# Reordering the first ten microseconds of a graph kernel: idle transposes, the splits of x and W2, and the first U product

**Profile.** The page is one execution under the profiler, slowest core; times in us unless marked ns, Lnnn a source line. Parts: engine busy times, 40 slices in busy tenths (PEclk is TensorE's granted clock), DMA queues, the critical chain, the costliest instruction groups (busy, mean ns, idle before and its releaser), DMA issues.

```text
span 408.7 us, 8113 instructions
## 1 busy us (share of the span) xinstructions
PE 395.1 (97%) x2491; PEld 352.5 (86%) x2491; DVE 334.8 (82%) x895; ACT 270.1 (66%) x555; POOL 307.0 (75%) x490
## 2 busy tenths in 40 slices
PE   7999999999999999999999999999999999999983
PEld 4888999888899999889989988999998889888772
DVE  3588888689888888888888889888888888887886
ACT  3657678476777667677766677776667677766541
POOL 1146687788888888888888888888888888876463
PEclk9999999999999999999999999999999999999998
DMA  7755455155545545545345455445445634321002
GB/s 187 140 90 107 79 114 112 33 113 115 92 92 94 113 91 106 116 87 121 82 104 94 104 111 113 91 94 115 77 106 107 116 68 92 63 56 37 26 27 77
DMA packets 157120, 38.44 MB, mean 94 GB/s; under 512 B 136211, under 2 KB 156820, under 8 KB 157078
## 3 DMA queue, kind: packets, MB, share of 16 engines
q1 hardware_dynamic: 156656, 37.67, 45.5%
q10 hardware_dynamic: 422, 0.27, 0.2%
HBM read 29.50 MB, written 8.41 MB: 93 GB/s over the span
## 4 chain that ended last, share of the span: by engine, by line
PE 83%; issue 4%; POOL 3%; POOLq 3%; ACT 3%; DVE 2%; DMA 1%; ACTq 0%
PE vh_ps L953 30%; PE go_ps L953 29%; PE u_ps L953 11%; PE e_ps L953 10%; PE ta_ps L961 4%; POOLq L279 1%; DMA wv<-in_L_gnn_Wv 1%; POOLq L277 1%; POOL xw L320 1%; POOL res L336 1%; ACT x L491 1%; ACT xw L429 0%; ACT z L419 0%; DVE score_scratch L624 0%; DVE et L722 0%
## 5 line engine op out<-in xcount | busy, mean ns | idle before, releaser
L468 ACT ACTIVATE xwx<-go_ps 128x256 f32<-128x256 f32 x60 | 23.1, 384 | 50.3 <-PE go_ps L953 50.1
L271 POOL TENSOR_TENSOR v_lo<-v,v_hi 128x512 fp32r<-128x512 f32 x30 | 39.0, 1301 | 18.3 <-ACT v_hi L396 18.2
L278 POOL TENSOR_TENSOR ln_rstd<-ln_var,minus_half 128x2 f32<-128x2 f32 x63 | 44.4, 704 | 9.0
L645 DVE BATCH_NORM_STATS2 bn<-y 128x6 f32<-128x256 f32 x126 | 47.1, 416 | 1.0
L320 POOL TENSOR_TENSOR xw<-xw,bias 128x512 f32<-128x512 f32 x32 | 41.8, 1305 | 3.7 <-ACT xw L429 3.7
L953 PE MATMUL vh_ps<-w_lo,xt_hi 128*128 128x512 f32 x128 | 43.4, 420 | 0.3 <-DVE v L801 0.3
L271 POOL TENSOR_TENSOR xt_lo<-xt,xt_hi 128x512 fp32r<-128x512 f32 x30 | 38.9, 1299 | 4.9 <-ACT xt_hi L396 4.9
L617 DVE TENSOR_TENSOR u_lo<-u_ps,u_hi 128x512 fp32r<-128x512 f32 x32 | 22.0, 687 | 24.9 <-ACT u_hi L396 24.9
L271 POOL TENSOR_TENSOR at_lo<-at,at_hi 128x512 fp32r<-128x512 f32 x31 | 40.2, 1297 | 1.8 <-ACT at_hi L396 1.8
L953 PE MATMUL vh_ps<-w_hi,xt_lo 128*128 128x512 f32 x128 | 40.2, 395 | 0.0
L953 PE MATMUL vh_ps<-w_hi,xt_hi 128*128 128x512 f32 x128 | 40.2, 394 | 0.0
(11 more groups left out here) (159 smaller groups left out, 1214.9 us busy)
## 6 DMA issues: line engine op xcount, KB each, us to landing
x<-in_x SPq DMA_DIRECT2D x32, 256.0 KB, 2.8
adjs<-in_adj SPq DMA_DIRECT2D x128, 64.0 KB, 3.2
result<-res SPq DMA_DIRECT2D x31, 256.0 KB, 3.8
xs<-in_x SPq DMA_DIRECT2D x120, 64.0 KB, 2.9
si_all<-si_rows SPq DMA_DIRECT2D x25, 128.0 KB, 4.0
wk<-in_L_gnn_Wk SPq DMA_DIRECT2D x3, 256.0 KB, 5.2
wcat<-in_L_gnn_W SPq DMA_DIRECT2D x1, 512.0 KB, 4.5
si_rows<-scores SPq DMA_DIRECT2D x25, 1.0 KB, 3.8
```

The lines of the kernel that those rows point to most:

```text
L271: nc.gpsimd.tensor_tensor(dst, src, hi.bitcast(f32), ALU.subtract).then_inc(finished, 1)
L278: nc.gpsimd.tensor_tensor(ln_rstd[:, layer], ln_var[:, layer], minus_half[:], ALU.pow)
L468: nc.scalar.activation(xwx[:, c % 2, b], go_bank(c)[:, b, D:2 * D], ACT.Copy)
L645: nc.vector.bn_stats(bn[:, b], y[:, b])
```

**Old kernel.**

| | us |
|---|---|
| time, median of 3 runs | 409.9 (408.84 to 409.91) |
| the profiled execution's time | 410.48 |
| its span | 408.7 |
| TensorE busy | 395.1 (97%) |
| VectorE busy | 334.8 (82%) |
| ScalarE busy | 270.1 (66%) |
| GpSimd busy | 307.0 (75%) |

**Computes.**

```python
Xw = X @ Wv + bv
sj, si = Xw @ aw[:d, 0], Xw @ aw[d:, 0]
e = leaky_relu(sj[:, None, :] + si[:, :, None] + ab[0], 0.2)
alpha = A * exp(e)
T = alpha / (sum(alpha, -1) + 1e-12)
H = X @ Wk[0] + bk[0] + (T @ X) @ Wk[1] + bk[1] + (T @ T @ X) @ Wk[2] + bk[2]
x = layernorm(x + relu(H))
agg = (adj @ x) / max(sum(adj, -1), 1e-6)
x = layernorm(x + relu(concat([x, agg]) @ W.T))
```

**Change tried.** TensorE makes twelve idle transposes ahead of everything, transposes x(0) before it repeats aw, and makes four instead of five idle transposes later. VectorE makes the low parts of x(0) and of W2 before the score columns. The first U is made in two passes: 256 columns as soon as the low part of W2 is there, and the two score columns, as six products for each half of the rows, when theirs is.

```diff
@@ VectorE
-            score_columns()
             low_first_xt(0)
             dve.wait_ge(a_w, W2)
             low(w2_lo[:, :, 0:D], wk[:, 2], w2_hi[:, :, 0:D], v_w)
+            score_columns()
             dve.wait_ge(a_w, W2_COLS)
             low(w2_lo[:, :, D:D + COLS], w2s[:], w2_hi[:, :, D:D + COLS], v_w)
@@ TensorE
+            def first_u_product():
+
+                pe.wait_ge(v_first, done(0))
+                pe.wait_ge(v_w, 1)
+                for b in range(NB):
+                    product(u_ps[:, b, 0:D], (xt_hi[:, 0], xt_lo[:, 0]), (w2_hi[:, :, 0:D], w2_lo[:, :, 0:D]), b)
+                pe.wait_ge(v_w, 2)
+                for b in range(NB):
+                    last = product(u_ps[:, b, D:D + COLS], (xt_hi[:, 0], xt_lo[:, 0]),
+                                   (w2_hi[:, :, D:D + COLS], w2_lo[:, :, D:D + COLS]), b)
+                last.then_inc(p_u, 1)
@@ TensorE's queue
             pe.wait_ge(g_ident, 1)
-            keep_clock(6)
+            keep_clock(12)
+            pe.wait_ge(s_x[0], 16)
+            transposed(first_banks[0], x[:, 0]).then_inc(p_xt, 1)
             pe.wait_ge(s_aw, 16)
             pe.wait_ge(g_row, 1)
             repeated(aw_ps, aw_row[:]).then_inc(p_aw, 1)
-            pe.wait_ge(s_x[0], 16)
-            transposed(first_banks[0], x[:, 0]).then_inc(p_xt, 1)
             pe.wait_ge(s_bv, 16)
             repeated(bv_ps, bv_row[:]).then_inc(p_bv, 1)
-            keep_clock(5)
-            pe.wait_ge(v_w, 2)
-            u_product(0)
+            keep_clock(4)
+            first_u_product()
```

**Outcome.** The edit cost 0.53% of the run time.

| | us |
|---|---|
| kernel before, median of 22 runs | 409.15 (408.74 to 410.04) |
| changed kernel, median of 22 runs | 410.13 (410.01 to 414.17) |
| ratio | 1.0053, 95% interval 1.0033 to 1.0073 |

The change makes the kernel slower by about half a per cent. The median hides the shape: 13 of the 22 runs lie at 410.0 to 410.3 us, one at 411.55, and eight at 412.9 to 414.2 us, while the runs of the kernel before fill 408.7 to 410.0 us without a gap. The profiled execution (413.32 us, span 411.5) is of the upper group.

The account below looks back on a forecast made before the run. The prediction took one chain in the first 15 us, up to the score broadcast, as the bound. The broadcast moving from 14.82 to about 13.3 us, with 1.2 us kept, gave 409.9 - 1.2 = 408.7 us, range 407.5 to 411.0.

Parts of the forecast that it names:

- TensorE's queue in the head sets the time, and a microsecond there is one at the end: First 15 us: one chain up to the score broadcast at 14.82 us; a microsecond won there is won at the end.
- Twelve narrow products at an estimated 0.06 to 0.1 us each: First U, score columns: twelve products of two columns, estimated at 0.06 to 0.1 us each.
- The longer block of transposes lifts the clock before U: Head, 1.65 to 5.7 us: about 4 us of transposes, somewhat likelier than not to lift the clock; U 1.69 instead of 2.94.
- It then stays high: Head after the clock rise: not stated; the forecast only gave U 1.69 us if the clock rises before it.
- The columns come at about the old time, 9.3 us: VectorE in the head: score columns ready at about 9.3 us as before, while U starts about 1 us earlier without them.
- The broadcast moves from 14.82 to 13.3 us, worth 1.2 us off 409.9: End of the head's chain: score broadcast about 1.5 us earlier, 1.2 us counted as kept, giving 408.7 us.
- The side that I named as the strongest against me: Head: clock stays low, U about 0.5 us later, small products over 1 us, 411.1 us; slower by over 0.3% given 0.22.

**Why the prediction was wrong.**

I forecast 408.7 us, faster; measured were 410.13 us against 409.15, 0.53% slower (0.33 to 0.73). **The main cause is the split of the first U.** Put into the kernel before by itself, it made it slower by 0.70% (0.45 to 0.95), with medians of 412.7 against 408.93 us. It adds twelve products, and each, though it streams two columns, takes as long as its 128x128 weights take to load: 0.213 us at the lower clock level (2.55 us for twelve) and 0.113 at the higher (1.36 us). The runs of the change fall into two groups. In the profile of the upper one (412.9 to 414.2 us) the clock was low until 17.5 us; in that of the lower one (409.9 to 410.3 us) it was high from about 6 us.

- *TensorE's queue in the head sets the time, and a microsecond there is one at the end*: right. In eight profiles the span was the start of the second U plus 391.2 us.
- *Twelve narrow products at an estimated 0.06 to 0.1 us each*: this step failed. No row of the kernel before gives such a price; I priced them nearly by their columns, while four transposes in the chain that I read took 0.85 us at the lower level, 0.213 each, with 128x128 weights for each. In the profile of the change, a pair of 2-column products started 0.43 us after the last, a pair of 256-column ones 0.42, and the weight loads were busy for 2.50 of 2.50 us. The Trainium skill, "TensorE: Matmul & The Clock Gate", section "LDWEIGHTS (loading the stationary operand)", says that a load costs by its columns, and gives columns / 1.2 in ns; for 128 columns an estimate from it is 107 ns. The trace agrees at the higher level, where one narrow product took 113 ns; at the lower one it took 213.
- *The longer block of transposes lifts the clock before U*: right in the lower group of runs only, and it brought little. With the clock high early, the product with aw took 1.22 us instead of 2.07. The Trainium skill, "TensorE: Matmul & The Clock Gate", section "Part 4: PE-mode transpose", says that transposes do not engage the full clock. Here TensorE had done nothing but transposes until 5.25 us, and the clock rose within the next 1.2 us, during the product with aw, so the measurement speaks against it for the transposes of this kernel.
- *It then stays high*: never said, but the sum needed it. This is the second cost of the split. With the clock high early, the granted clock fell to 0.51 from 12.4 to 15.8 us, after the narrow products. When they were made 258 columns wide instead of 2, the same stretch showed 1.00 and that group of runs took 408.7 instead of 410.0 us. TensorE and its weight loads were busy for all 1.36 us of the narrow products, and yet the clock did not hold.
- *The columns come at about the old time, 9.3 us*: true of the profile that I read, not of the kernel before in general. In a second profile of the kernel before, of an execution of 408.67 us, Wv landed at 5.3 us instead of 6.5, and the columns were ready at 8.3 us. In the change they come after the low parts of x and W2, and are ready at 9.1 to 9.3 us. The low half of W10 moves with them, from 10.7 us in that second profile to about 11.5, and holds VH. So even in the best case, clock high throughout and wide products, TensorE's timeline has the broadcast at 13.1 us, against 12.8 in that second profile of before: there was nothing left to win.
- *The broadcast moves from 14.82 to 13.3 us, worth 1.2 us off 409.9*: the end of this was near (13.1 with wide products, 13.7 with the change), the start was not typical. 14.82 us came from an execution of 410.48 us, above all 22 runs of before; the second profile had 12.96. And 409.9 us was the median of three runs, where 22 gave 409.15. With wide products and the clock high the kernel took 408.7 us, the very number of the forecast, and that is only 0.2 us under the kernel before (408.93).
- The reordering without the split took 410.26 against 408.93 us, 0.29% slower (0.18 to 0.40). One profile of it suggests how: the idle transposes ended early at the higher clock, TensorE idled 1.44 us for the columns, and U ran at a granted clock of 0.50. With twelve idle transposes in the gap one run of ten took 408.66 us, which fits but does not settle it. The shares of the split and the reordering need not add up to the change's, 0.53% in 22 runs and 0.83% in eight: each kernel has its own mix of runs with the clock high early, and the change's lower group (16 of its 30 runs) hides part of the split's price. In the profile of the upper group the second U starts at 20.29 us, against 15.62 in the second profile of before; of the 4.67 us between them 0.58 are a later start of U, and the rest the twelve products at the lower level and the later rise of the clock together.
- The side that I named as the strongest against me, a low clock and small products of over a microsecond for 411.1 us, had the right mechanism and was sized far too small: the twelve products took 2.55 us, and those runs 412.9 to 414.2 us. Its other half, U pushed back by 0.5 us, did not come: with the low clock U started at 8.87 us and not at 9.32.

What sets, from run to run, whether the clock rises early was not tested.

**What to carry to other kernels.**

Price a product by the larger of its columns and its weight load: at the lower level one product took 0.213 us with 2 and with 256 columns, and 0.425 with 512. Cutting two columns off a product to start it earlier buys a second set of weight loads, and pays only if the wait saved is longer than those. Before counting on a point of a profile that a clock rise or a transfer moves, look at where its execution stands among the other runs; a gain read against an unusually slow execution may already be there in the typical one. An idle block that lifts the clock is worth only what the work right behind it keeps: here a string of narrow products gave it back, and a wait of 1.44 us seems to have done so too.

**What the runs showed of the hardware that was not expected.**

- Making twelve products 129 times wider cost 0.20 us where they stood and saved about 1.3 us in all, by the clock that stayed up.
- The granted clock stood at 1.00 in the first 9 us of every profile, also where the product with aw took 2.07 us, the lower level, and not 1.22; in these profiles a low level appears in that column only after a fall.
- A small change of the head turned a spread of 1.3 us without a gap (408.7 to 410.0) into two groups 3 us apart (410.1 and 413 to 414).
